# Sorts, degree counts, norms and feed-forward stages of a graph network kernel with their hardware loops written out

## The edit

Eleven hardware loops become Python loops, so that the instructions of all rounds stand in the program one after the other: the counts (L158) and the placing (L215) of Sort, the four loops of Ffn (L452, L493, L504, L517), those of Norm on SyncE, VectorE, TensorE and ScalarE (L694, L782, L816), and the two of Degree (L869, L898). No instruction that does arithmetic on tiles, no DMA and no wait is added or left out; the waits compare with constants and the addresses are constants, and the register and branch instructions are gone. The loops of the sums over neighbours, of the five layers and of the attention block stay.

```diff
@@ Sort.dve @@
-        with dve.Fori(0, NT // 2) as i:
+        for i in range(0, NT // 2):
             for j in range(2):
                 counted(i * 2 + j, j)
@@ Ffn.sp @@
-        with sp.Fori(0, NG - 1) as g:
+        for g in range(0, NG - 1):
@@ Ffn.pe, and in the same way Ffn.act, Ffn.dve @@
-        with pe.Fori(0, NG) as g:
+        for g in range(0, NG):
@@ Norm.groups, for SyncE and VectorE @@
-        with eng.Fori(0, NG // 2) as i:
+        for i in range(0, NG // 2):
@@ Degree.dve @@
-        with dve.Fori(0, self.pairs) as i:
+        for i in range(0, self.pairs):
@@ Degree.pe @@
-        with pe.Fori(1, self.pairs) as i:
+        for i in range(1, self.pairs):
```

More of the change, by code:

```diff
@@ L503, in act @@
         hold(act)
-        with act.Fori(0, NG) as g:
+        for g in range(0, NG):
             for e in range(E):
@@ L516, in dve @@
         hold(dve)
-        with dve.Fori(0, NG) as g:
+        for g in range(0, NG):
             dve.wait_ge(self.base_here, (g + 1) * 16)
```

## The program it belongs to

```python
x = x + _L0_gnn_ref(_layernorm(x), edge_index, edge_weight, W1, b1, W2, b2)     # 100000 edges
x = x + _L0_ffn_ref(_layernorm(x)[None], router_w, w1, b1, w2, b2)[0]           # 8 experts, top 2
x = x + _L1_gnn_ref(_layernorm(x), edge_index, edge_attr_4, ...)                # 5 layers, 100000 edges
x = x + _L1_ffn_ref(_layernorm(x)[None], edge_index, W_gat, ...)[0]             # 65536 edges, 4 experts
```

## The kernel as it stood

| | us |
|---|---|
| three runs | 14275.82, 14316.38, 14320.24 |
| median | 14316.38 |
| the profiled execution, its own time | 14220.56 |
| its span, first to last instruction | 14218.8 |

### One profiled run, no edit

One profiled execution on the slowest core, in us unless ns is written; L12 is line 12 of the kernel. 1 busy time (PEld: TensorE's weight loads), 2 busy tenths in 40 slices (PEclk: granted clock), 3 DMA queues, 4 the chain that ended last, 5 costly groups with the idle time before them and its releaser, 6 DMA issues. The chain is left out here.

```text
span 14218.8 us, 158198 instructions
## 1 busy us (share of the span) xinstructions
PE 7586.1 (53%) x34918; PEld 5503.2 (39%) x34919; DVE 6529.1 (46%) x18936; ACT 1314.3 (9%) x3588; POOL 7369.4 (52%) x7692
## 2 busy tenths in 40 slices
PE   0002355552139677765655465555554655378877
PEld 0002344431026444444544344444443444233355
DVE  7336544411015356654444344434443444345566
ACT  0000000001001100001000100010001000123342
POOL 5772466635740255564666566656665666445400
PEclk9999866675569788877776777677776766578988
DMA  1000233211000133322333233323332333211203
GB/s 58 20 1 1 71 91 91 82 43 48 2 7 21 57 81 83 82 73 63 88 87 87 67 87 87 87 69 86 88 87 67 85 88 87 58 21 21 23 11 102
DMA packets 518785, 873.35 MB, mean 61 GB/s; under 512 B 180375, under 2 KB 355656, under 8 KB 517579
## 3 DMA queue, kind: packets, MB, share of 16 engines
q0 software_dynamic: 323968, 674.90, 18.6%
q1 hardware_dynamic: 194635, 196.60, 4.4%
HBM read 771.76 MB, written 105.62 MB: 62 GB/s over the span
## 5 line engine op out<-in xcount | busy, mean ns | idle before, releaser
L308 POOL DMA_INDIRECT p_layers_place<-nodesC,p_layers_idx x4160 | 3942.5, 948 | 2937.6 <-issue 1573.7
L393 PE MATMUL p_layers_bank<-p_layers_hots,p_layers_place 128*128 128x128 f32 x16640 | 3366.7, 362 | 2863.4 <-DVE agg L379 1513.9
L393 PEld LDWEIGHTS p_layers_bank<-p_layers_hots,p_layers_place 128*128 128x128 f32 x16640 | 2869.0, 257 | 3452.7 <-issue 1933.9
L379 DVE TENSOR_TENSOR agg<-agg,p_layers_bank 128x256 f32 x4160 | 1751.5, 421 | 2282.3 <-issue 858.9
L369 DVE TENSOR_SCALAR p_layers_hots<-iota,p_msg_edges 128x128 f32<-128x128 f32 x3328 | 997.6, 363 | 759.9 <-issue 599.8
L308 POOL DMA_INDIRECT p_gather_rows<-xn,p_gather_idx x832 | 788.3, 947 | 822.7 <-ACT p_gather_idx L302 578.6
L263 POOL DMA_INDIRECT listC<-h x782 | 777.1, 994 | 526.1 <-issue 253.0
L393 PE MATMUL p_agg_bank<-p_agg_hot,p_gather_rows 128*128 128x128 f32 x3328 | 685.9, 374 | 594.2 <-DVE agg L379 372.9
L263 POOL DMA_INDIRECT listA<-h x782 | 812.7, 1039 | 344.4 <-issue 341.0
L263 POOL DMA_INDIRECT listD<-recD,rowD x512 | 493.1, 963 | 785.3 <-issue 785.3
L393 PEld LDWEIGHTS p_agg_bank<-p_agg_hot,p_gather_rows 128*128 128x128 f32 x3328 | 602.8, 271 | 677.9 <-issue 373.6
(11 more groups left out here) (387 smaller groups left out, 8125.2 us busy)
## 6 DMA issues: line engine op xcount, KB each, us to landing
p_layers_place<-nodesC,p_layers_idx POOLq DMA_INDIRECT x4160
nodesC<-p_layers_place SPq DMA_DIRECT2D x24, 896.0 KB, 4.7
part_y<-rows SPq DMA_DIRECT2D x21, 896.0 KB
agg<-part_y SPq DMA_DIRECT2D x18, 896.0 KB, 10.3
p_gather_rows<-xn,p_gather_idx POOLq DMA_INDIRECT x832
x<-p_ffn_acc SPq DMA_DIRECT2D x14, 896.0 KB, 4.1
listA<-h POOLq DMA_INDIRECT x782
listC<-h POOLq DMA_INDIRECT x782
```

Of the source, the lines that this page charges most:

```text
L308: nc.gpsimd.indirect_dma_start(out=self.rows[s][:, u, :], out_offset=None, in_=self.table, in_offset=bass.IndirectOffsetOnAxis(ap=self.idx ...
L379: nc.vector.tensor_tensor(to, to, prod, ALU.add).then_inc(self.added[u], 1)
L393: ins = nc.tensor.matmul(self.bank[u][:, f * P:(f + 1) * P], self.g.rows[s][:, u, f * P:(f + 1) * P], self.hot[s][:, u, :], start=True, st ...
```

## A guess before measuring

While GpSimd's scatters run, each queue instruction was taken to cost 1.40 us, so loop instructions bound sort C and matmuls Degree. Terms -8 - 31 - 2 - 3 = -44 us, from median 14316.4 to 14272 us; range 14170 to 14375 us.

## Timing with the edit

Run time went down by 0.64%.

| | before | with the change |
|---|---|---|
| median of 4 runs, us | 14306.77 | 14211.19 |
| lowest to highest | 14275.82 to 14320.24 | 14201.07 to 14219.33 |
| span of the profiled execution | 14218.8 | 14210.8 |

The ratio is 0.9936, 95% interval [0.9917, 0.9954]: 0.64% or some 92 us faster, 66 to 119 us by the interval. The forecast was 44 us.

What follows compares the result with a forecast made beforehand.

Steps and rivals of the forecast that it cites:

- (1): Setup, first part of the placing: without the loop GpSimd starts earlier and the stage ends earlier; -8 us, bounds 0 and -8.3.
- (2): Sort of list C: idle 94.4 us (counts) and 370.9 us (pairs) go; ends at 649 (other end 821), not 1114.
- (3): Degree: halves cost 43.40 us until list A is through, 3.08 after; with sort C's change -31 us, bounds -51 and +2.
- (4): Feed-forward: matmuls set the price beside scatters, no gain afterwards; -2 us allowed for group starts, bounds 0 and -7.
- (5): Norms, four of 7 groups: a few register instructions on a chain over four engines; -3 us, bounds 0 and -15.
- nothing reaches the end: Rival, chance 0.22: in sort C each tile instruction pays 1.40 us, scatters slow by 10 us; -16 us, 14300 us.
- Own making: Rival, chance 0.10: loops' register instructions cause the slow stretch; without them Degree runs at 3.08 us; -320 us, 13996 us.
- Straight code must be fetched: Rival, chance 0.18, slower: fetches of written-out code wait behind scatters, 34 us each, taken at five; 14442 us.

Runs made afterwards that it cites:

- c1_same: The kernel before, unchanged, run once more for its trace; median 14282.23 us, ratio 1.0004 to before.
- c2_sort: The kernel before with only Sort's two loops (counts, placing) written out; median 14219.38 us, ratio 0.9969 to before.
- e2_ffn: The kernel before with only Ffn's four loops written out; median 14309.98 us, ratio 1.0002 to before.
- e1_norm: The kernel before with only Norm's loops (L694, L782, L816) written out; median 14277.83 us, ratio 0.9975 to before.
- e3_after: The changed kernel, all eleven loops written out, run once more beside its parts; median 14226.62 us, ratio 0.9945 to before.
- d2_nops: The changed kernel with a second hold ahead of each L203 and L209, which left no instruction; median 14130.30 us, ratio 0.9963.
- d3_late: The changed kernel with list A's 654 scatters of place_first held back until sort D has its places; one run, 14391.75 us.
- e4_swap: The changed kernel with place_first's order turned to sort C, sort D, Degree; median 14097.44 us, ratio 0.9852 to before.
- d4_eight: The changed kernel with at most 8 scatters on their way instead of 24, in every stage; ratio 0.9959.

## Afterwards

### Why the prediction was right, and where it was short

(1) *Setup, -8 us.* Right in place and cause, 11.5 us by size: the first scatter at 110.70 instead of 122.20. I counted the idle time before L198. A pair of windows fell from 2.39 to 1.94 us, 0.45 us 24 times, of which only some 0.33 had stood as idle time before L198; the 3.0 us before L209 stayed (2.6).

(2) *Sort C.* The loops' idle time went, but not all of it. I took a tile instruction to be free beside scatters, by the seven of the earlier trace rows, and named 1.40 as the other end; the truth is between in form and amount: 2.80 a count and 8.40 a pair, not 0.95 and 7.01, nor 14.0 a pair. The same seven instructions at 7.43 us instead of 3.79 show that the row misled. They stood behind a loop that issued few tile instructions, so perhaps nothing was queued ahead of them; that is a reading, not shown. It would fit c1_same's first counts, which are cheaper than the later ones. Sort C ended at 717, between the 649 and 821 given.

(3) *Degree.* Right: the sort's 395 us earlier end was worth 8 more halves ahead of the quick ones, 25 us, beside the 12 us by which those begin sooner (1195.84 instead of 1208.04). Halves 43 to 45 us apart, 13 begun by 1191, against 15 forecast because of (2). Together 37 us by the traces, 39 forecast, and c2_sort's runs say 44, with an interval of 23 to 66. Sort C ended 68 us later than forecast, which cost 2 of the 10 halves booked, 6 us, and the setup gave 4 us more than booked: that the two together come out within 2 us is partly luck. "On TensorE the price is one per matmul" is right as an amount; the matmuls themselves run in 1.91 us for 16.

(4) *Ffn, -2 us.* Right: e2_ffn 1.0002. Beside scatters a tile's four matmuls cost 11.20 us, looped or not, and after them the loops were under the work (379 ns and no idle time in both).

(5) *Norms, -3 us, bounds 0 and -15.* This is the step that failed: -36 us by e1_norm, interval 19 to 51. The prediction knew the price of a register instruction in the slow stretch, but let the stretch begin at 436.18 us, by one trace, and so placed the norm of place_first (308 to 408 us there) ahead of it, "nothing in step with the scatters". In c1_same SyncE's issues take up to 0.71 us from 337.82 us on, and the looped norm, on VectorE as well as on SyncE, pays from its third group of seven on. A norm of 16.4 us a group was the exception among four traces. The sum was made against a profiled execution 95.8 us below its median, and the prediction said so, but carried the sum over to the median unchanged. That gap was a warning, though not a proof: of the 95.8 us the long norm accounts for 35, the layers alone differ between executions by more than the rest, and the record doesn't say that this execution ran on the chip of the three runs.

So the total, -44 forecast and 92 measured in the result's runs, 79 (e3_after, 62 to 97) and 52 us (d2_nops, 14176.29 x 0.0037, 33 to 72) on other chips, is short by one mis-sized term in the same direction. The last of the three has the forecast within its interval: why the gain is smaller on that chip isn't known, and no trace of before was taken on it. The verdict "faster" was given less than even odds, 0.42, because of it.

The rivals: *nothing reaches the end* fell with c2_sort. *Own making* fell with the halves, still 44 us apart when no loop is left on VectorE or TensorE, and with the scatters moved away, in d3_late, they never wait. *Straight code must be fetched*: all 32 extra fetches came, 9 of the changed kernel's 76 within the time of scatters against 5 of 44 before, and nothing stretched for them: one stands at 839 us, between halves at 834.5 and 879.3, 44.8 us apart like their neighbours, two among mixture tiles that stay 11.20 us apart. By the Trainium skill, "Runtime: NRT & Kernel Launch", section Instruction fetch mechanics, such fetches are mostly hidden; these traces agree. The other rule of the Trainium skill, about 108 ns for a compare-and-branch ("Advanced Engine Details and Errata", section Control Flow Timing), would leave some 18 us to win in all by the prediction's 170 rounds, which are those of Sort alone (VectorE's branches fell by 218, from 565 to 347); beside scatters a round of two counts shrank from 8.40 to 5.60 us. One sum of the rivals is off: in *own making* the 8 us of the setup are counted twice, once in the 1200 us and once by themselves.

What stays open: which of Norm's loops it was (e1_norm writes all of them out, and in the slow norm VectorE's own work and the steps to SyncE's stores both grow); why the norm is caught in some executions and not in others (c2_sort's, with scatters 11 us earlier, was not, but that is one trace); what the scatters share with all other queues; why the stretch sets in and goes away while they run, and outlasts them (in the trace of before the mixture tiles from 4110.4 to 4144.0 us are still 11.2 us apart, the last scatter of list C was issued at 4090.4); and whether it is there without the profiler.

### What to carry to other kernels

In these profiled executions a register instruction of VectorE that is free in one stage costs 1.40 us in another, where a queue of small indirect writes runs; unroll there first, and read the price from the stage itself, in more than one trace. Shortening work that runs beside such a queue is worth only what it brings forward behind it: ask what follows on the same engines, and put last the work that the queue slows most (here 14 times: 44 against 3 us a half) and ahead of it what it slows least (sort D, 2.4 times). And when the profiled execution lies 0.7% under the median of its runs, take a second one before a sum is carried over: the term that is missing may be nearly as large as all the others (here 36 against 44 us).

### What was not expected of the hardware

- While GpSimd issues indirect writes of 128 small rows every 1.27 to 1.40 us, VectorE needs 1.40 us for each loop or wait instruction, and by a fit as much for each tile instruction beside them; TensorE runs the 16 matmuls of a half in 1.91 us, yet halves follow one another only every 44.8, which is 2.80 for each matmul with its weight load. 49 counts take 46 us without scatters; beside them 46 to 131 us written out, by how early the stretch begins, and 136 to 181 looped.
- The state sets in some time after the scatters begin, and not always the same: at 436 us in the first trace, 314 us after the first scatter, at 338 us in c1_same, 216 us after it; with the loops gone behind the first 20 counts (e4_swap), 29 (after) or all 49 (d4_eight).
- Five layers of identical code took 7119 to 7235 us from the first to the last L379 over the traces, a spread of 116 us on a 14.2 ms kernel, more than this change is worth.
